# Router blocks in pieces beside the expert units, and the second LayerNorm spread over three units with its scaling on GpSimd

### What is the reference?

```python
def attn(x):                        # 16 heads of 64, 4096 keys, D = 1024
    q, k, v = heads(x @ Wq.T), heads(x @ Wk.T), heads(x @ Wv.T)
    a = softmax(einsum('nhqd,nhkd->nhqk', q, k) / sqrt(64))
    return merge(einsum('nhql,nhld->nhqd', a, v))

def ffn(x):                         # 16 experts, 6 a token, HIDDEN = 1024
    p = softmax(x @ router_w.T + router_b)
    top_p, top_i = top_k(p, 6)
    top_p = top_p / (sum(top_p) + 1e-10)
    gate = scatter(top_p, top_i)    # tokens x 16
    acc = maximum(sum(gate), 1e-10)
    out = sum(x @ expert_w[e] * gate[:, e] for e in range(16)) / acc
    return out + 1e-10 * sum(top_p)

x = layernorm(x + attn(x))
x = layernorm(x + ffn(x))
```

### What does the change do?

- `gating` becomes a generator of four pieces, one a step of the program, instead of one block; the router exponential comes one step earlier and `ranks` one later. The units of a block's router are put at the end of the list of pending units instead of its front.
- The program no longer empties the router's list between attention and the experts. The last two blocks (tokens of tiles 12 to 15) pass LayerNorm, router and ranks in steps beside the first expert units, two steps and one pending unit to each unit.
- The order of units becomes a list `seq`: tiles 0 to 11 of pair 0, tiles 0 to 7 of pair 1, tiles 12 to 15 of pair 0, tiles 8 to 15 of pair 1, then pair by pair as before. `gather`, `run_expert` and `put_back` read it (not shown). The loads of the experts that follow pair 0 are issued after its last unit, which is now unit 23.
- `place` of the first three units and `gather(0)` are issued before attention's last values; for that the gather's two PSUM banks move from 3 and 4 to 4 and 5, and those of the add back from 5 and 6 to 3 and 6.
- In the last pass, a tile's statistics are issued one unit later and ahead of the add back, and its `rstd` and scaling one unit after that. The scaling is one `tensor_scalar` (subtract the mean, multiply by rstd) on GpSimd for tiles 0 to 13 and on VectorE for 14 and 15, in place of two ACTIVATEs and two drains on ScalarE.

```diff
@@ -114,8 +114,6 @@
     MV = alloc("s_MV", [128, NT * 2], dt.float32)
     LV = alloc("s_LV", [128, NT], dt.float32)
     RS = alloc("s_RS", [128, NT], dt.float32)
-    NM = alloc("s_NM", [128, NT], dt.float32)
-    NB = alloc("s_NB", [128, NT], dt.float32)
     LG = alloc("s_LG", [128, 32], dt.float32)
     EX = alloc("s_EX", [128, 32], dt.float32)
     SL = alloc("s_SL", [128, 32], dt.float32)
@@ -492,10 +490,11 @@
         vdrain()
         lg_tok[qb] = V.tick(lambda v: v.tensor_tensor(
             l3, l3, SM[:, 0:2].unsqueeze(2).to_broadcast([128, 2, NE]), ALU.subtract))
-        if qb < NQB - 1:
-            at(step[0] + 3, lambda: router_exp(qb))
-            at(step[0] + 4, lambda: gating(qb))
-            at(step[0] + 6, lambda: next_up([ranks(qb)]))
+        pieces = gating(qb)
+        at(step[0] + 2, lambda: router_exp(qb))
+        for k in range(4):
+            at(step[0] + 3 + k, lambda: next(pieces))
+        at(step[0] + 7, lambda: next_up([ranks(qb)]))
         yield 1
 
     def router_exp(qb):
@@ -518,6 +517,7 @@
         for i in range(2):
             V.do(lambda v, i=i: v.max(M8[:, i * 8:(i + 1) * 8], EX[:, i * NE:(i + 1) * NE]))
         vdrain()
+        yield
         V.do(lambda v: v.reciprocal(sm(2), sm(1)))
         V.do(lambda v: v.reduce_sum(sm(3), m3[:, :, 0:6], axis=AX.X))
         V.do(lambda v: v.tensor_tensor(s3, e3, m3[:, :, 5:6].to_broadcast([128, 2, NE]), ALU.is_ge))
@@ -574,6 +577,8 @@
             CNT[:, qb * 32:(qb + 1) * 32], PS[0:1, b * 512 + 32:b * 512 + 64]))
         free[b] = [rank_tok[qb]]
         vdrain()
+        if qb == NQB - 1:
+            at(step[0] + 2, flags)
         yield 1
@@ -582,7 +587,7 @@
 
     e_tok, eps_tok = {}, {}
     p_tok, pt_tok, gs_tok, xs_tok, e_end, hi_tok, lo_tok, sc_tok = ({} for _ in range(8))
-    YB, GB, OB2, MB = (0, 1, 2), 3, (5, 6), 7
+    YB, GB, OB2, MB = (0, 1, 2), 4, (3, 6), 7
 
     def load_e(e, gates=()):
         for gate in gates:
@@ -674,15 +679,19 @@
             T.do(mm)
         return T.tick(mms[-1])
 
+    seq = ([(0, t) for t in range(12)] + [(1, t) for t in range(8)]
+           + [(0, t) for t in range(12, NT)] + [(1, t) for t in range(8, NT)]
+           + [(p, t) for p in range(2, NPE) for t in range(NT)])
+
     def place(u):
-        p, t = divmod(u, NT)
+        p, t = seq[u]
         V.wait(rank_tok[t // 2])
         V.wait(const_tok)
         V.wait(xs_tok.get(u - 3))
         p_tok[u] = V.tick(lambda v: put_op(v, put(u), p, t, 0))
 
     def gather(u):
-        p, t = divmod(u, NT)
+        p, t = seq[u]
         T.wait(p_tok[u])
         T.wait(const_tok)
         claim(MB)
@@ -864,12 +873,10 @@
         S.do(scalar)
 
     def normal2(t):
-        S.do(lambda s: s.drain())
-        S.do(lambda s: s.activation(NB[:, t:t + 1], NM[:, t:t + 1], AF.Identity,
-                                    bias=0.0, scale=RS[:, t:t + 1]))
-        S.do(lambda s: s.drain())
-        Y.wait(S.tick(lambda s: s.activation(acc(t), acc(t), AF.Identity,
-                                             bias=NB[:, t:t + 1], scale=RS[:, t:t + 1])))
+        line = G if t < NT - 2 else V
+        line.wait(rs_tok[t])
+        Y.wait(line.tick(lambda e: e.tensor_scalar(acc(t), acc(t), mv(t, 0), RS[:, t:t + 1],
+                                                   ALU.subtract, ALU.mult)))
         load(Y, d_y[t * 128:(t + 1) * 128, :], acc(t), yO)
@@ -879,14 +886,14 @@
 
     per_pair = NQB * WPB
     last0 = (NPAIR - 1) * per_pair
-    for qb in range(NQB - 1):
+    for qb in range(NQB):
         base = (last0 + (qb + 1) * WPB) // 2 + 2
         for i in range(2):
             t = qb * 2 + i
             at(base + i, lambda t=t: stats(t))
             at(base + 4 + i, lambda t=t: normal1(t))
         at(base + 3, lambda qb=qb: rstd(qb * 2, 2))
-        at(base + 7, lambda qb=qb: next_up(
+        at(base + 7, lambda qb=qb: pending.extend(
             [turn1(qb * 2 + i, half) for i in range(2) for half in range(2)] + [logits(qb)]))
 
     pending.extend([unit_kq(0, 0, 0), unit_kq(0, 0, 1), unit_v(0, 0), unit_kq(0, 1, 0),
@@ -918,6 +925,9 @@
             ended = kc_ == NKC - 2
             values(todo.pop(0))
         fill(8 if n < NLEAD else 4 if c == 0 else 3)
+        if m == NWIN // 2 - 4:
+            for u in range(3):
+                place(u)
         for fn in later.pop(m, []):
             fn()
         if r == per_pair // 2 and c + 2 < NPAIR:
@@ -928,61 +938,37 @@
                 run(pending.pop(0))
             load_e(0, [(T.sem, T.n)])
             load_e(1)
+    gather(0)
     while todo:
         values(todo.pop(0))
-
     att_end = (T.sem, T.n)
     load_e(2, [att_end])
     load_e(3)
     settle()
-    step[0] = NWIN // 2
-    while later or pending:
-        while later:
-            for fn in later.pop(min(later)):
-                fn()
-        for unit in list(pending):
-            run(unit)
-        pending.clear()
-
-    last_batch = {
-        0: lambda: (stats(14), stats(15), rstd(14, 2)),
-        1: lambda: (normal1(14), normal1(15)),
-        2: lambda: run(turn1(14, 0)),
-        3: lambda: run(turn1(14, 1)),
-        4: lambda: run(turn1(15, 0)),
-        5: lambda: run(turn1(15, 1)),
-        6: lambda: run(logits(7)),
-        7: lambda: router_exp(7),
-        8: lambda: gating(7),
-        9: lambda: run(ranks(7)),
-        10: flags,
-    }
-
-    def finish(t):
-        stats(t)
-        vdrain()
-        mv_tok[t] = V.tick(lambda v: v.tensor_scalar(NM[:, t:t + 1], mv(t, 0), -1.0, None, ALU.mult))
-        rstd(t, 1)
-        normal2(t)
-
-    for u in range(3):
-        place(u)
-    for u in range(2):
-        gather(u)
+    gather(1)
+
+    at_end = {p: max(u for u in range(NU) if seq[u][0] == p) for p in range(NPE)}
     for u in range(NU):
-        p, t = divmod(u, NT)
+        p, t = seq[u]
         run_expert(u)
         if u + 2 < NU:
             gather(u + 2)
         if u + 3 < NU:
             place(u + 3)
+        if p == NPE - 1 and t > 1:
+            stats(t - 2)
         if u > 0:
             put_back(u - 1)
-        if u in last_batch:
-            last_batch[u]()
-        if p == NPE - 1 and t > 0:
-            finish(t - 1)
-        if t == NT - 1 and p < NPE - 1:
+        if p == NPE - 1 and t > 2:
+            rstd(t - 3, 1)
+            normal2(t - 3)
+        for k in range(2):
+            step[0] = NWIN // 2 + 2 * u + k
+            for fn in later.pop(step[0], []):
+                fn()
+        if pending:
+            run(pending.pop(0))
+        if u == at_end[p] and p < NPE - 1:
             spill(p, u)
             if p == NPE - 2:
                 spill(p + 1, u)
@@ -990,7 +976,11 @@
                 for i in range(2):
                     load_e(2 * p + 4 + i, [e_end[u], o_end[p]])
     put_back(NU - 1)
-    finish(NT - 1)
+    for t in (NT - 3, NT - 2, NT - 1):
+        if t > NT - 3:
+            stats(t)
+        rstd(t, 1)
+        normal2(t)
 
     Y.wait((yO, 16 * NT))
     G.wait((yO, 16 * NT))
```

### Where does the old version spend its time?

The page is one execution under the profiler, slowest core; times in us unless marked ns, Lnnn a source line. Parts: engine busy times, 40 slices in busy tenths (PEclk is TensorE's granted clock), DMA queues, the critical chain, the costliest instruction groups (busy, mean ns, idle before and its releaser), DMA issues.

```text
span 1869.8 us, 55280 instructions; the slowest of 8 cores (1798.2 to 1869.8 us)
## 1 busy us (share of the span) xinstructions
PE 1592.6 (85%) x23036; PEld 1018.2 (54%) x23176; DVE 731.3 (39%) x1729; ACT 1329.1 (71%) x1658; POOL 20.1 (1%) x41
## 2 busy tenths in 40 slices
PE   6899999999999999999766589999299999479774
PEld 3566565555655556555444345667165656256442
DVE  3222222222222222222477555656155656245455
ACT  3799999999999999999977256545144545234454
POOL 1000000000000000000000000000000000000000
PEclk9999999999999999999988699999699999789897
DMA  9910000100101001001300403150042240040011
GB/s 149 251 19 2 3 19 2 19 2 2 19 2 19 2 2 19 2 2 34 60 2 7 86 2 70 24 93 2 3 92 43 52 90 5 2 93 3 36 69 80
DMA packets 9912, 69.42 MB, mean 37 GB/s; under 512 B 1232, under 2 KB 1264, under 8 KB 6544
## 3 DMA queue, kind: packets, MB, share of 16 engines
q0 software_dynamic: 5008, 48.45, 14.2%
q1 hardware_dynamic: 4608, 16.78, 2.4%
HBM read 105.10 MB, written 8.39 MB: 61 GB/s over the span
## 4 chain that ended last, share of the span: by engine, by line
PE 75%; issue 11%; ACT 5%; DVE 5%; DVEq 3%; DMA 1%; ACTq 0%; POOL 0%; POOLq 0%
PE s_PS L653 24%; PE s_PS L334 14%; PE s_PS L362 13%; PE s_PS L232 8%; PE s_PS L256 6%; PE s_PS L666 6%; ACT s_PR L343 4%; PE s_PS L641 3%; DVEq L173 2%; DMA s_XT<-xs 1%; ACT s_PR L720 1%; DVE s_ST L410 1%; DVE s_X1B L457 1%; DVEq L778 1%; DVE s_PR L724 1%
## 5 line engine op out<-in xcount | busy, mean ns | idle before, releaser
L343 ACT ACTIVATE s_PR<-s_PS 128x1024 bf16<-128x1024 f32 x1024 | 947.4, 1205 | 51.7 <-PE s_PS L334 48.8
L334 PE MATMUL s_PS<-s_KV 64*128 64x256 bf16 x4096 | 353.3, 275 | 48.0 <-ACT s_PR L343 38.8
L362 PE MATMUL s_PS<-s_KV,s_PR 128*128 128x65 bf16 x8192 | 346.5, 195 | 0.6 <-issue 0.6
L362 PEld LDWEIGHTS s_PS<-s_KV,s_PR 128*128 128x128 bf16 x8192 | 284.6, 98 | 110.5 <-issue 110.5
L720 ACT ACTIVATE s_PR<-s_PS,s_GS 128x512 bf16<-128x512 f32 x256 | 173.2, 684 | 230.0 <-PE s_PS L653 129.7
L724 DVE SCALAR_TENSOR_TENSOR s_PR<-s_PS,s_GS,s_PR 128x512 bf16<-128x512 f32 x256 | 190.1, 750 | 317.8 <-ACT s_PR L720 316.2
L653 PE MATMUL s_PS<-s_KV,s_WP 128*64 128x512 bf16 x2080 | 252.5, 395 | 51.7 <-DVE s_PR L724 29.5
L334 PEld LDWEIGHTS s_PS<-s_KV 64*128 64x128 bf16 x4096 | 142.2, 94 | 245.6 <-issue 201.3
L653 PE MATMUL s_PS<-s_XT,s_WP 128*64 128x512 bf16 x2080 | 251.7, 393 | 22.9 <-issue 19.7
L653 PEld LDWEIGHTS s_PS<-s_KV,s_WP 128*64 128x64 bf16 x2080 | 140.8, 114 | 150.4 <-issue 70.8
L653 PEld LDWEIGHTS s_PS<-s_XT,s_WP 128*64 128x64 bf16 x2080 | 145.5, 114 | 114.5 <-issue 38.2
(11 more groups left out here) (85 smaller groups left out, 680.9 us busy)
## 6 DMA issues: line engine op xcount, KB each, us to landing
s_XT<-ew POOLq DMA_DIRECT2D x8, 2048.0 KB, 18.0
s_KV<-ew POOLq DMA_DIRECT2D x8, 2048.0 KB, 18.0
s_XT<-xs POOLq DMA_DIRECT2D x8, 1024.0 KB, 35.7
s_ACC<-xtm SPq DMA_DIRECT2D x16, 512.0 KB, 17.5
y<-s_ACC SPq DMA_DIRECT2D x16, 512.0 KB, 2.6
s_WP<-wp POOLq DMA_DIRECT2D x7, 768.0 KB, 6.9
s_WP<-wp POOLq DMA_DIRECT2D x1, 512.0 KB, 14.3
s_WP<-wp POOLq DMA_DIRECT2D x1, 256.0 KB, 4.5
```

What stands on the lines that cost most here:

```text
L334: return t.matmul(PS[:, o:o + 256], kt_buf(c)[rows, (kc + k) * 128:(kc + k + 1) * 128], q_buf(c)[rows, qb * 256:(qb + 1) * 256], start=Tru ...
L343: act[n] = S.tick(lambda s: s.activation(PR[:, (n % RING) * 1024:(n % RING + 1) * 1024], PS[:, i * 1024:(i + 1) * 1024], AF.Exp, bias=-3.0 ...
L362: return t.matmul(PS[:, o:o + 65], PR[:, p:p + 128], v_buf(c)[:, v0:v0 + 65], start=(kc + k == 0 and h == 0 and q == 0), stop=(kc + k == N ...
```

### What were the times without the change?

| | |
|---|---|
| time, three executions | 1878.62 us median (1874.89 to 1952.55) |
| profiled execution: time, span | 1871.31 us, 1869.8 us (core 0, the slowest) |
| spans of the cores | 1798.2 to 1869.8 us |
| granted TensorE clock, mean by core | 0.945 to 0.959 |
| busy over the span | PE 85%, ACT 71%, DVE 39%, GpSimd 1% |
| busy from 800 to 860 us | PE 57.21, ACT 59.53, DVE 13.19 of 60 us |
| busy from 860 to 1027 us (last pair of heads) | PE 120.86, ACT 143.41, DVE 95.40 of 167 us |
| Exp of 128x1024 (L343) | 1205 ns each, 0.925 us apart where ScalarE is full |
| high part (L720), low part (L724), add back (L738) | ScalarE 684 ns, VectorE 750 ns, VectorE 682 ns each |
| second LayerNorm's scaling (L871), 128x1024 f32 | ScalarE 1240 ns |
| first LayerNorm's scaling (L438), 128x1024 f32 | VectorE 0.81 us |
| two bn_stats of 128x512 and the aggregate (L410, L412) | VectorE 1.49 us from first to last |
| load of one expert, issue to landing | 12.4 to 26.1 us, median 18.0 |

### Did it help?

The kernel now needs 4.0% less time.

Against the kernel before the changed kernel takes 0.9595 of the time (95% interval 0.9565 to 0.9624). That is about 1800 us where the kernel before takes 1876.8 us. The profiled execution took 1800.6 us, with a span of 1799.0 us on core 0 against 1869.8 us before: 70.8 us less.

The account below looks back on a forecast made before the run. No engine is full; TensorE waits behind VectorE's ordered queue in three places. Gains of 12 + 14 + 29 + 2 = 57 us take 1878.6 to 1822 us, range 1800 to 1848.

Parts of the forecast that it names:

- three places: TensorE stands still behind VectorE's ordered queue: last attention pair (12 us), after attention (14 us), last pass of 16 units (29 us).
- Last pass, predicted 29 us plus 2 us at the end: Last pass of 16 units: spreading statistics, rstd and scaling gains (7.4 - 5.6) x 16 = 29 us; last chain 2 us less.
- the 5.6 us a unit: Last pass: expected time of a unit after the change, with VectorE at about 4.6 us a unit.
- Between attention and experts, predicted 19 us less 5 us given back: From last epilogue to first expert product: early gather and router blocks between expert units gain 14 us net.
- the 25 us shrink to some 6: From last epilogue to first expert product: 25 us, 14.4 us of them TensorE waiting for gates, become some 6.
- I give 5 us back: Expert units: about 13 us of VectorE work moves beside units already carrying a router block, costing 5 us.
- Gating in pieces, predicted 12 us in the last pair of heads: Last attention pair: gating cut in four lets copies from bank 7 in between; 12 us gained of 28.1 us waits.
- about 16: Last attention pair: VectorE work per block in us, of 19.7 us a block takes; the change leaves it as is.
- The expert loads, no cost predicted: Pair 2's loads start after unit 23 instead of 15, land within 26 us against some 39 us until use: no cost.
- The rival, GpSimd too slow: Last pass grows if GpSimd's 128x1024 scaling takes over 10 us and slows VectorE: about 1885 us; slower overall given 0.03.

### Why was the prediction right, and where its sum was short?

The prediction said that TensorE stands behind VectorE's ordered list in three places, and that the time falls from 1878.6 to 1822 us, 57 us. It fell by 0.0405 of 1876.8 us, 76 us (70.8 us by the spans of the two traces), to about 1800 us, the very edge of the stated range of 1800 to 1848 us. All three places and their mechanisms were right; every term was mis-sized, two of them too small and one too large. The stretches of the traces add up so: last pass and end 39.1 us for 31, between attention and experts 25.0 us for 14, last pair of heads 8.4 us for 12, and 1.7 us lost in stretches that nothing was forecast for.

**The main cause is the second LayerNorm of the last pass, 39 us.** Before, VectorE's statistics and ScalarE's rstd, scaling and next high part followed each other inside every unit, so that each engine waited over 3 us for the other and a unit took 7.80 us. With that whole part put back into the changed kernel its unit took 7.80 us again and the time rose from 0.9595 to 0.9803 of the kernel before. With the old order alone put back, and the scaling left on GpSimd, a unit took 5.89 us and the kernel 11.4 us more; with the new order and the scaling back on ScalarE a unit took 4.85 us and the kernel nothing more that can be measured. Counted from the second LayerNorm as before, the new order alone is thus worth 0.9803 - 0.9613 of 1877 us, 36 us, the scaling on GpSimd alone (with ScalarE's bias and VectorE's negated mean gone) 0.9803 - 0.9678, 23 us, and both together 39 us: each shortens the same round, spreading the steps over three units is enough by itself, and where that is done the scaling's place brings nothing. Which step of the new order does it, statistics ahead of the add back or rstd a unit later, no run separates.

**Last pass, predicted 29 us plus 2 us at the end; measured 35.4 us plus 3.7 us.** The sum was (7.4 - 5.6) x 16 us, with 7.4 us where twelve units took 7.80 us each. The step that failed is the 5.6 us a unit. The prediction had itself counted 4.6 us for VectorE, below TensorE's 4.85 us, and then added a margin that nothing in the trace asked for: the unit came out at 4.85 us, and VectorE was busy for 50.8 of 58.2 us in twelve units. With 4.85 us its own sum would have been 41 us.

**Between attention and experts, predicted 19 us less 5 us given back; measured 24.1 us and nothing given back.** Before, the router blocks ran alone for 25 us between attention's last epilogue (the copy of its last results out of PSUM) and the first expert product. The step "the 25 us shrink to some 6" failed, because the first gather stands ahead of attention's last values and the first product starts 1.1 us behind the last epilogue. The step "I give 5 us back" failed too: from the gathered copy of the first unit to that of the 35th it took 187.5 us against 188.4 us before, with two router blocks beside these units instead of one. With the old drained stretch put back, and the first gather left where it was, the kernel took 0.9717 instead of 0.9595 of the time before, 25.5 us more by the span of core 0; 21 us of that lie in the stretch itself, and one block fewer beside the units made these only 2.7 us shorter. What the early gather and the new order of the units are worth alone was not run.

**Gating in pieces, predicted 12 us in the last pair of heads; measured 8.4 us there, and 8.7 us where it wasn't counted.** In that pair TensorE waits for a turned tile to be copied out of PSUM bank 7, and these waits fell from 25.3 to 16.2 us. They set the pace: the last five blocks took 99.2 us before and 90.8 us after, where ScalarE's exponentials alone would take 5 x 14.8 = 74 us, and the waits are nearly all of the difference. They don't fall to nothing because the copies still stand behind statistics and first LayerNorm; VectorE was busy for 71.7 us of these five blocks before and 71.2 us after (14.3 and 14.2 us a block, where the prediction counted about 16). But with gating in one stretch again the kernel lost 18.0 us: 8.7 us in attention and 8.7 us in the first expert units, where a whole stretch of gating stood ahead of a copy that a unit's gather waited for, up to 6.0 us. So the pieces are the main reason why nothing was given back beside the units, and this is the link that the prediction's sum lacked.

Put back one at a time, the three parts cost 39, 20 and 23 us by the ratios, 82 us where all together gained 76 us; with an interval of 3 to 6 us to either side of each ratio the two don't contradict each other.

**The expert loads, no cost predicted:** the stretch with the middle 80 units took 501.6 us against 502.0 us, so none was seen.

**The rival, GpSimd too slow, did not come.** It takes 3.78 us a tile, under the 4.85 us of a unit:

```profile
1744.49 3.78 POOL L878 TENSOR_SCALAR s_ACC<-s_ACC,s_MV,s_RS 128x1024 f32<-128x1024 f32 x1 [1.07 <-ACT s_RS L418]
1749.34 3.78 POOL L878 TENSOR_SCALAR s_ACC<-s_ACC,s_MV,s_RS 128x1024 f32<-128x1024 f32 x1 [1.07 <-ACT s_RS L418]
```

Its condition, over 10 us, was far off (the price that the prediction gave it, about 1885 us in all, was not worked out there), and VectorE did not slow beside it. The trace before had no row for GpSimd's speed, so that this term held was a guess that came out; the run with the scaling on ScalarE shows that the gain did not hang on it.

### What carries over to other kernels?

Where two engines with ordered lists wait for each other inside one round and neither is full, look at what stands ahead of the next round's first step; giving each step of the side work a round of its own brought the pace back to the full engine here, whichever engine did it, as long as that engine's own work in a round stays shorter (with the scaling on VectorE it was 5.14 us against TensorE's 4.85 us). Cut a long stretch of small dependent operations before placing it beside other work, and count its worth in every stage that it will stand in, here two. When the remaining work of each engine is shorter than the pace of the full one, forecast that pace; a margin needs a reason from the trace.

### What did the runs show of the hardware?

GpSimd's `tensor_scalar` on 128x1024 f32 took 3.78 us, VectorE's the same operation 0.81 us and ScalarE's ACTIVATE 1.24 us. GpSimd was busy for 37.2 us of the 58.2 us in which twelve units of the last pass went by, and VectorE's operations beside it kept their lengths. The window of the changed kernel (us, then PE, PEld, DVE, ACT and POOL busy, clock, DMA share, GB/s):

```profile
1713.73:1771.95 58.22, 58.22 (x724) 36.62 (x722) 50.81 (x105) 33.30 (x70) 37.22 (x10) 1.00 0.21 83
```

The low part took 746 ns there (747 ns before), the add back 674 ns (683 ns), bn_stats 685 ns (685 ns). The page "SBUF — State Buffer" of the Trainium skill (section "SBUF: two separate sides") says that VectorE and GpSimd share a port pair as an exclusive lock, which concerns VectorE's instructions in a two-port mode or with two SBUF inputs. The low part and the add back read PSUM and one SBUF tile (the low part also a column of gates), and bn_stats one SBUF tile; the trace agrees in that none of them was held up. The one instruction of VectorE in these units with two SBUF inputs, the placement (L617), fell between two scalings (it started at 1743.62 us; one scaling ended at 1743.42 us, the next began at 1744.49 us) and took 281 ns against 282 ns before, so the lock itself was not tried there.

The granted clock over these twelve units was 1.00, which is the 2.4 GHz level. Over the same units before it was 0.95, with TensorE waiting for the low part by up to 2.8 us at a time (window and wait of the kernel before):

```profile
1745.50:1839.08 93.58, 67.59 (x742) 42.78 (x738) 54.15 (x120) 51.18 (x97) 0.00 (x0) 0.95 0.16 64
PE s_PS L653 <- DVE s_PR L724: 23.6, 11, 2.8
```

An expert product of 128x512 took 398 ns on average there and 379 ns after.
